# A retention stage with scores on row tiles, values on column tiles, and a new order of a tile's work

### What does this kernel compute?

```python
q, k, v, g = h @ q_w, h @ k_w * scaling, h @ v_w, h @ g_w
qr, kr = theta_shift(q, sin, cos), theta_shift(k, sin, cos)
qk = jnp.einsum('bhsd,bhtd->bhst', qr, kr) * mask       # causal, with a decay for each head
denom = jnp.clip(jnp.abs(jnp.sum(qk, axis=-1, keepdims=True)), 1.0, None)
o = jnp.einsum('bhst,bhtd->bhsd', qk / denom, v_h)
o = rms(o)                                              # over the 16 values of a head
x = residual + (jax.nn.silu(g) * o) @ out_w
```

### What was edited?

Scores: two ScalarE copies, through a mask of even and odd heads, replace the eight; each score matmul uses 32 of the 128 partitions (two heads) and streams 256 columns, eight to a tile, with four row groups in four PSUM banks. Own products: v, padded to 32 columns, is the weights, the masked scores of a head stream over it (128 columns), and four heads lie on four groups of 32 columns. The result is transposed, so ScalarE copies it to SBUF and four transposes bring it back; the state's part is added after them. The columns of the gate and rows of the output weight are permuted on the host to the new order of heads. The order of a tile's work on each engine is rebuilt: own products are no longer interleaved, and `squares`, `under_root`, `scale_heads`, `gate_output` and `rest_of_output` move by part of a tile.

```diff
+        def head_of(b, r):
+            return GH * (r // 2) + 2 * b + r % 2
...
-            def scores(t, b):
...
-                nc.tensor.matmul(ps[:, ACC + b, :], qkT[:, t % 2, 1, g, :], bc[:, g, part, :],
-                                 start=True, stop=True).then_inc(score_done, 1)
+            def scores(t):
+                pe.wait_ge(qX_done, 2 * (t + 1))
+                if t > 0:
+                    pe.wait_ge(att_done, NB * t)
+                else:
+                    pe.wait_ge(ylo_done, 8)
+                for g in range(NG):
+                    for b in range(NB):
+                        rows = slice(b * 2 * DH, (b + 1) * 2 * DH)
+                        last = nc.tensor.matmul(ps[:, ACC + b, g * 2 * P:(g + 1) * 2 * P], qkT[rows, t % 2, 1, g, :],
+                                                qX[rows, t % 2, g].rearrange("p e s -> p (e s)"),
+                                                start=True, stop=True, skip_group_check=True)
+                        if g == NG - 1:
+                            last.then_inc(score_done, 1)
...
+            def own_transposed(t):
+                if t + 1 < T and (t + 1) % NCH < NCH - 1:
+                    pe.wait_ge(st_mul, states(t + 1) + 1)
+                elif t > 0:
+                    pe.wait_ge(oT_done, t)
+                for b in range(NB):
+                    pe.wait_ge(att_done, NB * t + b + 1)
+                    for r in range(HB):
+                        last = nc.tensor.matmul(ps[r * VP:(r + 1) * VP, 2, b * P:(b + 1) * P], v1[:, t % KEEP, head_of(b, r), :],
+                                                att[:, t % 2, b, r, :], start=True, stop=True, skip_group_check=True)
+                last.then_inc(own_done, 1)
...
             def numerators(t):
-                def own(b, r):
...
-                    ins = nc.tensor.matmul(ps[:, 3, h * V1:(h + 1) * V1], att[:, t % 2, b, r, :], v1[:, t % KEEP, h, :],
-                                           start=c == 0 and h == 0, stop=True, skip_group_check=True)
...
+                pe.wait_ge(oT_done, t + 1)
+                if t > 0:
+                    pe.wait_ge(on_done, t)
+                for b in range(NB):
+                    last = nc.tensor.matmul(ps[:, 3, b * P:(b + 1) * P], oT[:, b, :], ident[:], is_transpose=True,
+                                            start=b == 0, stop=t % NCH == 0, skip_group_check=True)
+                if t % NCH > 0:
+                    pe.wait_ge(st_done, states(t))
+                    for g in range(NG):
+                        dst = ps[:, 3, :].rearrange("p (b r v) -> p b r v", r=HB, v=VP)[:, :, 2 * g:2 * g + 2, 0:V1]
+                        last = nc.tensor.matmul(dst, qkT[:, t % 2, 0, g, :],
+                                                st[:, t % 3, g, :].rearrange("p (b e v) -> p b e v", e=2, v=V1),
+                                                start=False, stop=True, skip_group_check=True)
+                last.then_inc(av_done, 1)
...
             # TensorE, retention
                 for s in range(T):
                     heads_transposed(s)
+                    state_product(s)
                     if s >= 3:
                         out_project(s - 3)
-                    small = numerators(s - 1) if s >= 1 else []
...
-                    project(min(s + 1, T - 1), "qk" if s < T - 1 else "vg", own[:H // 2])
-                    if 0 < s < T - 2:
-                        project(s + 1, "vg", own[H // 2:])
...
-                    for b in range(NB):
-                        scores(s, b)
-                        if b == 1 and s >= 2:
-                            out_transposed(s - 2)
+                    if s < T - 1:
+                        project(s + 1, "qk")
+                    scores(s)
+                    if s >= 1:
+                        own_transposed(s - 1)
+                    if 0 < s < T - 1:
+                        project(s + 1, "vg")
+                    if s >= 1:
+                        numerators(s - 1)
+                    if s >= 2:
+                        out_transposed(s - 2)
                 out_project(T - 3)
-                pe.wait_ge(att_done, NB * (T - 1) + KD)
+                own_transposed(T - 1)
                 transpose_tokens(2, 0)
                 out_transposed(T - 2)
...
             # TensorE, mlp: all of numerators(T - 1) comes in between the first units
-                        for product in earlier:
-                            product()
+                        numerators(T - 1)
                         out_project(T - 2)
...
             # ScalarE
-                for r in range(GH):
-                    nc.scalar.activation(qX[:, :, r, :], qkT[:, t % 2, 0], ACT.Copy,
-                                         scale=blocks[:, r * V1:r * V1 + 1]).then_inc(qX_done, 1)
+                for e in range(2):
+                    nc.scalar.activation(qX[:, t % 2, :, e, :], qkT[:, t % 2, 0], ACT.Copy,
+                                         scale=pair_mask[:, e:e + 1]).then_inc(qX_done, 1)
+            def keep_own(t):
+                act.wait_ge(own_done, t + 1)
+                if t > 0:
+                    act.wait_ge(av_done, t)
+                nc.scalar.activation(oT[:], ps[:, 2, :].rearrange("p (b s) -> p b s", s=P), ACT.Copy).then_inc(oT_done, 1)
...
             # VectorE, retention
                 for s in range(T):
+                    if s >= 3:
+                        rest_of_output(s - 3)
+                    if s >= 2:
+                        under_root(s - 2)
...
-                    if s >= 1:
-                        under_root(s - 1)
-                    if s == T - 1:
-                        normalise(2, of_half(0), z, rms, False)
-                    if s >= 2:
-                        rest_of_output(s - 2)
                     mask_scores(s, 0)
                     mask_scores(s, 1)
-                    if 1 <= s < T - 1:
-                        scale_heads(s - 1)
+                    if s >= 2:
+                        scale_heads(s - 2)
                     mask_scores(s, 2)
                     mask_scores(s, 3)
...
+                rest_of_output(T - 3)
+                under_root(T - 2)
+                normalise(2, of_half(0), z, rms, False)
                 add_output(T - 3)
+                scale_heads(T - 2)
                 rest_of_tokens(2, 0, final_w)
                 rest_of_output(T - 2)
...
             # GpSimd, retention
                     if s >= 2:
-                        gate_output(s - 2)
+                        inverse_rms(s - 2)
                     if s + 1 < T:
                         add_rotated(s + 1)
...
-                    if s >= 1:
-                        inverse_rms(s - 1)
+                    if s >= 2:
+                        gate_output(s - 2)
                     residual_base(s)
+                inverse_rms(T - 2)
                 gate_output(T - 2)
```

More of the change, by code:

```diff
@@ L41 @@
 V1 = DH + 1
+VP = 32
 GV = GH * V1
@@ L122, in build @@
         qkT = sb("qkT", [P, 2, 2, NG, P])
-        qX = bc[:].rearrange("p g b (r s) -> p g (b r) s", s=P)
-        v1 = sb("v1", [P, KEEP, H, V1])
+        pair_mask = sb("pair_mask", [P, 2])
+        qX = bc[:, :, 0, :].rearrange("p b (g e s) -> p b g e s", g=NG, e=2)
+        v1 = sb("v1", [P, KEEP, H, VP])
+        oT = sb("oT", [P, NB, P])
         sgate = sb("sgate", [P, KEEP, D])
@@ L181, in build @@
         tr_done, qkT_done, qX_done = sem("tr_done"), sem("qkT_done"), sem("qX_done")
+        own_done, oT_done = sem("own_done"), sem("oT_done")
         v_kept, score_done, att_done = sem("v_kept"), sem("score_done"), sem("att_done")
@@ L323, in _ @@
             sp.dma_start(blocks[:], a["blocks"]).then_inc(table_in, 16)
+            sp.dma_start(pair_mask[:], a["pair_mask"]).then_inc(table_in, 16)
             sp.dma_start(cos_t[:], a["cos_t"].rearrange("(c p) d -> p c d", p=P)).then_inc(table_in, 16)
@@ L511, in mlp @@
                 n0, count, _ = PART["fc"]
-                small = numerators(T - 1)
-                earlier, own = small[:-H], small[-H:]
                 def between(i):
                     if i == 1:
-                        for product in earlier:
-                            product()
+                        numerators(T - 1)
                         out_project(T - 2)
@@ L526, in between @@
                         transpose_tokens(2, 1, [TH - 1])
-                slab_part("fc", between, ((), own))
+                slab_part("fc", between)
             def project(t, which, fill=()):
@@ L540, in project @@
                     if t >= 4:
-                        pe.wait_ge(z_done, t - (2 if t == T - 1 else 3))
+                        pe.wait_ge(z_done, t - 3)
                 aside = shares(3 * KD, fill)
@@ L574, in state_product @@
-            def state_product(t):
[L576 to L588, removed]
@@ L590, in numerators @@
-            def numerators(t):
[L593 to L600, removed]
-                def own(b, r):
```

(92 more changed lines are left out.)

### Where does the old version spend its time?

How to read it: one execution, slowest core, us unless ns; L and a number is a source line. 1 busy time by engine, 2 the same in 40 slices (tenths; PEclk the granted TensorE clock), 3 DMA queues, 4 the chain that set the end, 5 groups by cost and what they waited for, 6 DMA issues and landing times.

```text
span 510.3 us, 8510 instructions
## 1 busy us (share of the span) xinstructions
PE 486.0 (95%) x2704; PEld 403.7 (79%) x2704; DVE 277.0 (54%) x526; ACT 217.0 (43%) x410; POOL 174.0 (34%) x173
## 2 busy tenths in 40 slices
PE   7999999999999789999999879978999999999996
PEld 3688888888888647777875768966888888888885
DVE  5648655555555674445545433267555555555545
ACT  4753433443343245444433245536543344334431
POOL 4219222222221434444463449532222222222220
PEclk9999999999999899999997689999999999999999
DMA  8224524423436000000000001211153442344302
GB/s 267 58 75 139 144 88 128 127 89 91 124 106 215 12 1 1 1 1 1 1 0 2 21 12 51 72 34 41 46 163 90 131 120 96 85 131 123 93 22 82
DMA packets 43095, 39.34 MB, mean 77 GB/s; under 512 B 3824, under 2 KB 33792, under 8 KB 43072
## 3 DMA queue, kind: packets, MB, share of 16 engines
q1 hardware_dynamic: 42768, 38.82, 25.1%
q10 hardware_dynamic: 304, 0.21, 0.2%
HBM read 37.84 MB, written 1.18 MB: 76 GB/s over the span
## 4 chain that ended last, share of the span: by engine, by line
PE 83%; DVE 9%; POOL 4%; ACT 2%; issue 2%; DVEq 0%; POOLq 0%; ACTq 0%
PE ps L349 24%; PE ps L353 23%; PE ps L351 23%; PE ps L571 5%; PE ps L608 4%; POOL f L1267 2%; DVE y L892 2%; DVE stats L882 1%; PE ps L669 1%; DVE hT_lo L958 1%; PE ps L374 1%; ACT bc L831 1%; DVE x L972 1%; POOL rstd L1185 1%; DVE hid L954 1%
## 5 line engine op out<-in xcount | busy, mean ns | idle before, releaser
L958 DVE TENSOR_TENSOR hT_lo<-hid,hT_hi 128x512 fp32r<-128x512 f32 x88 | 80.1, 910 | 102.2 <-ACT hT_hi L741 102.2
L349 PE MATMUL ps<-yT_hi,gu_hi 128*128 128x512 f32 x320 | 128.1, 400 | 2.7 <-DVE yT_lo L906 2.0
L353 PE MATMUL ps<-yT_lo,gu_hi 128*128 128x512 f32 x320 | 127.3, 398 | 0.0
L351 PE MATMUL ps<-yT_hi,gu_lo 128*128 128x512 f32 x320 | 127.0, 397 | 0.0
L349 PE MATMUL ps<-d_hi,hT_hi 128*128 128x256 f32 x352 | 101.3, 288 | 3.9 <-DVE hT_lo L958 3.9
L351 PE MATMUL ps<-d_hi,hT_lo 128*128 128x256 f32 x352 | 100.6, 286 | 0.0
L353 PE MATMUL ps<-d_lo,hT_hi 128*128 128x256 f32 x352 | 100.6, 286 | 0.0
L1205 POOL TENSOR_TENSOR d_lo<-raw_d,d_hi 128x256 fp32r<-128x256 f32 x44 | 33.8, 768 | 141.9 <-ACT d_hi L710 141.8
L1198 POOL TENSOR_TENSOR gu_lo<-raw_gu,gu_hi 128x512 fp32r<-128x512 f32 x36 | 47.2, 1313 | 86.4 <-ACT gu_hi L704 86.4
L349 PEld LDWEIGHTS ps<-d_hi,hT_hi 128*128 128x128 f32 x352 | 68.1, 193 | 8.2 <-DVE hT_lo L958 5.0
L349 PEld LDWEIGHTS ps<-yT_hi,gu_hi 128*128 128x128 f32 x320 | 60.6, 189 | 14.6 <-issue 2.4
(11 more groups left out here) (130 smaller groups left out, 532.1 us busy)
## 6 DMA issues: line engine op xcount, KB each, us to landing
bc<-comb_T SPq DMA_DIRECT2D x64, 256.0 KB, 3.5
raw_gu<-in_Wg SPq DMA_DIRECT2D x32, 128.0 KB, 3.0
raw_gu<-in_Wu SPq DMA_DIRECT2D x32, 128.0 KB, 2.9
raw_d<-in_Wd SPq DMA_DIRECT2D x32, 128.0 KB, 2.1
x<-in_x SPq DMA_DIRECT2D x4, 256.0 KB, 3.5
cos_t<-in_cos_t SPq DMA_DIRECT2D x1, 1024.0 KB, 5.9
sin_t<-in_sin_t SPq DMA_DIRECT2D x1, 1024.0 KB, 9.3
raw_gu<-in_fc_w SPq DMA_DIRECT2D x8, 128.0 KB, 2.3
```

The source lines that it names most:

```text
L349: nc.tensor.matmul(dst, w_hi, m_hi, start=start, stop=False, skip_group_check=True)
L351: nc.tensor.matmul(dst, w_lo, m_hi, start=False, stop=False, skip_group_check=True)
L353: last = nc.tensor.matmul(dst, w_hi, m_lo, start=False, stop=stop, skip_group_check=True)
L958: nc.vector.tensor_tensor(hT_lo[:, j, h], hid[:, j], hT_hi[:, j, h].bitcast(F32), ALU.subtract).then_inc(hlo_done, 1)
```

### How long did it take before?

| | us |
|---|---|
| median of three runs | 517.18 (511.33 to 519.02) |
| profiled execution, its own time | 512.03 |
| span of the profiled execution | 510.3 |
| TensorE busy in the span | 486.0 (95%) |
| VectorE busy | 277.0 (54%) |
| ScalarE busy | 217.0 (43%) |
| GpSimd busy | 174.0 (34%) |
| TensorE's share of the chain that ended last | 83% |
| scores (L571), share of that chain | 5% |
| own-tile products (L608), share of that chain | 4% |

### What did the forecast say?

The prediction took TensorE to bound the retention stage: 5.9 us a tile becomes 3.3, saving 2.6; seven steady tiles save 18 us, filling and draining give 2 back, so 517.18 us less 16 gives 501 us, range 489 to 512.

### Faster or slower?

Change in run time: -4.9%.

| | before | after |
|---|---|---|
| median of ten runs, us | 511.19 (508.31 to 519.02) | 485.89 (483.72 to 487.85) |
| ratio of after to before, 95% interval | | 0.9514 (0.9489 to 0.9538) |
| span of the profiled execution, us | 510.3 | 483.7 |
| mean granted TensorE clock | 0.975 | 0.982 |
| one steady tile, score group to score group, us | 12.06 | 8.19 |

A forecast was written before the change was run, and what follows sets the result against it.

The forecast's parts named there:

- the side: Whole kernel: faster by over 2% at chance 0.68, within 2% at 0.22, slower at 0.10.
- What bounds the kernel: Retention stage, steady tiles: TensorE bounds it, busy 10.00 of 10 us; VectorE, ScalarE and GpSimd have 4.68, 5.24, 5.50.
- Scores: TensorE, each tile: eight score records of some 3.5 us become four rounds of 256 columns, 0.9 us.
- Own products: the step that failed: TensorE, each tile: 32 records priced at 2.44 us become eight rounds of 0.9 us, plus 0.44 us transposing back.
- the prediction's best case: TensorE, each tile: new scores, own products and transposes back take 2.2 us at best, in place of 5.9 us.
- The allowance for overlap and waits: Each tile: imperfect overlap and waits on the new ScalarE copy raise 2.2 us to 3.3 us.
- The sum: Retention stage: 2.6 us saved a tile, 18 us over seven steady tiles, less 2 for filling and draining: 16 us.
- The starting point: Whole kernel: the time before the change, 517.18 us, from which the forecast saving was taken.
- The way to end slower: Small tiles don't run together: 1.5 us more than before over eight tiles, 529 us; slower had chance 0.10.

### Why the prediction had the side right and the size wrong

The cause of the gain is that matmuls on four row groups or four column groups of TensorE stream at the same time. A tile's scores went from 3.53 to 1.08 us, and its own products from 3.44 to 1.01 us, plus 0.44 us of transposes back and 0.20 us on the matmul that follows, on an engine that was hardly ever idle; the tile went from 12.06 to 8.19 us and the kernel from 511.19 to 485.89 us. With every small matmul put on one group, so that the results come from part of the data, and all else kept, the same records took 3.72 and 3.68 us at full clock and the kernel 530.04 us. The Trainium skill, TensorEngine Tiling (Array Packing), section Key Properties, says that tiles work independently and can load weights and multiply in parallel; the 44 us from 485.89 to 530.04 agree with it.

- **What bounds the kernel.** The prediction said TensorE, through the steady tiles. Right: it was busy 10.00 of 10 us before and 9.94 after, both at full clock, and through the steady tiles no other engine came over 8 us in 10.
- **Scores.** Right: 3.5 to 0.9 us was forecast, 3.53 to 1.08 measured.
- **Own products: the step that failed.** The prediction priced the 32 old records at 2.44 us a tile, the sum of their pieces in the chain of waits. They were issued in between the projections' matmuls, and part of their cost stood in those pieces: eleven of twelve projection records took 0.32 us or more beside them and 0.23 alone. By difference the own products cost 3.44 us; put back as one block they took 3.48 us at full clock. The new ones take 1.01 us, with 0.44 for the transposes and 0.20 on the projection record right behind, for which the sum had no term. They gave 1.8 us a tile, where the prediction's best case had 1.1.
- **The allowance for overlap and waits.** Nearly right. For the three new groups (scores, own products, transposes back) the prediction took 2.24 us a tile at best and 3.3 with all waits. They took 2.53 us, the record behind the own products 0.20 more, and the rest of a tile 0.38 us more, mostly the output projection (0.71 to 0.98 us): 3.11 us.
- **The sum.** Of the 1.27 us between the 2.6 us a tile forecast and the 3.87 measured, 1.0 is the price of the old own products and 0.2 what the allowance had too much. From the first score group to the last the seven tiles took 81.5 us before (185.76 to 267.30) and 52.5 after (184.96 to 237.42), 29 us less in place of 18. The first of the seven alone went from 11.92 to 5.73 us, since a tile's own products now follow the scores of the next tile and the last ones fall into the end of the stage. That end took 3.7 us back (2.2 before the MLP's first matmul; from there to its steady part 27.2 us became 28.7), not 2. Both ran in part at a lower clock, before and after, so these are not waits alone.
- **The starting point.** The 501 us were the saving of 16 us taken from a median of three runs, 517.18. Ten runs of the same kernel have a median of 511.19. Of the 15 us by which the forecast time missed, 6 are this and 9 the size of the saving.
- **The way to end slower** was that small tiles don't run together, with 529 us. It did not happen; made to happen, by one group for all, it took 530.04 us, with a tile 1.3 us longer than before where 1.5 was said. That the totals are so near is luck in part: 529 was 12 us over 517.18, and 530.04 is 19 over 511.19.
- **What the prediction didn't see** is that the parts don't add up one by one, and that the order is a condition of what the scores gain. With the scores alone put back the kernel took 509.64 us; with the own products alone put back, 520.53; with only the new order kept, 528.38; with the scores alone changed in the old order, 522.98. None is clearly faster than the 511 us before. The scores alone keep little of their gain because the old order hid a chain of 4.7 us (squares, sum, GpSimd's power of 2.93 us, scaling) largely behind the 3.5 us of old scores; with short scores TensorE waited up to 2.66 us a tile for it, and tiles at full clock took 11.74 and 10.96 us. That the whole came out no faster is, by estimate, the clock. The own products put back lose beyond their 2 us a tile because the granted clock falls to 0.50 behind a block of them (mean 0.937 against 0.982). On four column groups, where their block takes 1.01 us, they leave the clock at 1.00 through the steady tiles.

What stays open: how much of the loss with the scores alone changed is clock, and why the clock fell behind some blocks of the old own products and not behind others. The whole change in the old order of work was not run, so what the new order is worth to the own products is not shown.

### What carries over to other kernels?

Where an engine interleaves two kinds of work, price one kind by the whole stretch less what the other takes alone (here 3.44 us), not by its own pieces in the chain (2.44). When a long piece of the critical engine is made short, list the chains that lay hidden behind it, and move their consumer a step later in the same change; a part tried alone may lose what the whole wins. A product with a short stream and a full weight load is worth swapping (the small side as weights, the long side streamed) when four such can lie on four column groups, even with a copy and four transposes to pay for: here 3.44 us became 1.65.

### What did the runs show of the hardware?

- Own products with four neighbours on four column groups took 1.08 us for 32 records in the timeline; with eight records of one group in a row, 2.46; all on one group, 3.68. The scores took 1.15, 1.17 and 3.72 us: with four records of a row group in a row nothing was lost. The Trainium skill, TensorE: Matmul & The Clock Gate, section Part 2: What happens when you issue a matmul, says that matmuls keep program order and only weight loads are pulled ahead. These runs bear it out only in part. If a matmul that waits for its own group held up all behind it, the own products with eight in a row would take, as an estimate from 0.115 us a record (3.68 over 32), 29 records one after another, some 3.3 us, and they took 2.46; and the scores would have become longer, and did not. No run here explains this.
- The granted clock can fall while TensorE is never idle. With the own products in their old form (weights of 128 x 128, 17 columns streamed) as one block of 3.48 us, it went from 1.00 to 0.50 right behind the block, with TensorE busy 1.00 in every us from 190 to 199. In the kernel before the same records, spread between projections, ran at 1.00 in the steady tiles, but behind 18 of them in a row (264.96 to 267.46) it fell to 0.50 too, from 267 to 273 us, with TensorE busy 1.00 from 264 on. It is not this form alone: with all scores on one row group the clock fell from 1.00 to 0.50 within a block of them (204 to 207 us), with TensorE busy 1.00. Other such blocks ran at 1.00 throughout.
